# Roots for pairs of routed tiles, finished from step 5 on, and totals read straight from two PSUM banks

## The chip, the cores and the metric

The kernel runs on one core of a Trainium2 chip. The metric is the device time of one execution, in microseconds. Every time below comes from three timed runs of the kernel before and from one profiled execution of it.

## The reference

One transformer block on x of shape (2, 1024, 128): causal attention with 16 heads of 8, rotary embedding, a residual and a layer norm, then a mixture of experts with a residual and a second layer norm. The change lies in the last part:

```python
logits = x @ Wr                                   # 8 classes
probs = softmax(logits)
p, ind = top_k(probs, 2); only the best is used   # TOP_K - 1 = 1
acc = sum over j < 7 of swiglu(x, Wu[j], Wg[j], Wd[j]) * (ind == j)
out = 2.0 * p * acc + swiglu(x, Wu_s, Wg_s, Wd_s) # routed + shared expert
x = layernorm(x + out)                            # 2048 rows of 128, float32
```

A token whose best class is the eighth has no routed expert.

## The kernel before

The program has four stages, each a block of five engine programs written by hand: projections, row maxima, attention, experts. Every engine runs its program strictly in order, and semaphores are the only link between engines. Nothing is scheduled by a planner.

In the last stage (`experts`) the 2048 tokens are first ranked by class. GpSimd (POOL) scatters their rows by indirect DMA into a buffer in HBM in which each expert owns whole tiles of 128 rows; there are 22 such tiles (`ROUTED`). In parallel the shared expert's output plus the residual is made for all tokens (`sums`). For tokens without a routed expert this is all: their rows are normalised in four chunks and stored to the output as base rows (SP, `store_base`; VectorE's `base_rows` makes the chunks 2 and 3 in the steps given by `BASE_STEPS`). The rows of `sums`, with the token's weight as a last column, are scattered the same way and come back per tile as `sum_in`.

Then the 22 tiles go through a pipeline, one step each:

- TensorE (PE), step i: turn tile i+1 (`turn_tile`, L1172), gate and up of tile i (L1181), down of tile i-1 (`down`, L1190), which waits for the hidden of that tile and, before the change, for the copy of the y before it, since there is one PSUM bank for y.
- ScalarE: copy of the turned tile, copy of the next tile's expert weights, silu of the gate.
- VectorE, step i: hidden of tile i+1 (`make_hidden`, L1435), copy of y of tile i from PSUM (`copy_y`, L1442), and then the finishing of the tiles that `FINISH[i]` names. Finishing a tile is `tile_statistics` (total, L1449; batch-norm statistics, L1453 and L1455; variance plus epsilon, L1457) and `normalise_tile` (L1464), which waits for the inverse root and for a free buffer of four (`returned`).
- POOL: `root` (L1047) takes the variance to the power -1/2, `give_back` (L1052) sends the normalised rows of a tile to their tokens by indirect DMA. The first give-back must come after all base rows are stored, since it overwrites some of them.

Before the change `FINISH` spreads the 22 tiles over the steps 5 to 21, in the order of the tiles. VectorE normalises tile k-1 and then takes the statistics of tile k; POOL does root(i), then give_back(i-1).

Of the kernel before, what the change touches and what calls it, by code (L numbers as in the profile page):

```python
# [22 lines left out]
P = 128  # L23
# [5 lines left out]
N = B * T  # L29
# [24 lines left out]

SAFE_SCORE = 64.0
EARLY = NC_Q
Y_BUFS, OUT_BUFS = 8, 4
X_PORTIONS, SUM_PORTIONS = (0, 2, 8, 15, 22), (0, 4, 12, 22)
ACT_BASE, BASE_STEPS = 2, (1, 3)


FINISH_LAG = 5
FINISH = [[k for k in range(ROUTED)
           if FINISH_LAG + k * (ROUTED - 1 - FINISH_LAG) // (ROUTED - 1) == i] for i in range(ROUTED)]

# [832 lines left out]
def experts(nc, d, m, ctx):  # L898
# [9 lines left out]
    with ExitStack() as own:  # L908
# [6 lines left out]
        def sem(name):  # L915
# [9 lines left out]
        ps_proj = {EARLY: ps_wide[:, :], EARLY + 1: ps_h[:, :]}  # L925
        ps_rank = ps_h[:, 0:NT * E_ALL].rearrange("p (t e) -> p t e", t=NT)
        ps_tot = ps_wide[:, 0:E_ALL]
        attT, late_xT = sb("attT", [P, 2, QC]), sb("xT", [P, CHUNKS - EARLY, QC])
        xT = [m.xT[:, n, :] for n in range(EARLY)] + [late_xT[:, n, :] for n in range(CHUNKS - EARLY)]
        gate, shared_hT = sb("gate", [P, 2, QC]), sb("shared_hT", [P, 2, KB, QC])  # L930
        tileT = sb("tileT", [P, 2, P])
        hT = sb("hT", [P, 2, HID])
        w_now = m.v[:, :, :].rearrange("p n c -> p (n c)").rearrange("p (two h n) -> p two h n", two=2, h=2)
        y_sb = sb("y", [P, Y_BUFS, C])
# [5 lines left out]
        total, normal = sb("total", [P, 2, C]), sb("normal", [P, OUT_BUFS, C])  # L940
# [31 lines left out]
        totalled, tile_var_ready, tile_rooted = sem("totalled"), sem("tile_var"), sem("tile_rooted")  # L972
# [4 lines left out]
        down_ready, y_copied = sem("down_ready"), sem("y_copied")  # L977

        with nc.Block() as block:  # L979
            @block.sync  # L980
# [30 lines left out]
            @block.gpsimd  # L1011
            def _(pool):

                for n in range(EARLY, CHUNKS):
                    row_scales(pool, m, n, var_ready, n - EARLY + 1, scaled)

                pool.wait_ge(ctx.rows_filled, ctx.ROWS_FILLED)
                pool.wait_ge(slots_ready, 1)
                for t in range(NT):
                    pool.indirect_dma_start(  # L1020
                        out=d.rows[:, :], out_offset=bass.IndirectOffsetOnAxis(ap=slot_to[:, t:t + 1], axis=0),
                        in_=m.rows[:, t, :], in_offset=None).then_inc(scattered, 16)

                def base_scales(n):

                    chunk = slice(n * TPC, (n + 1) * TPC)
                    pool.wait_ge(base_var, n + 1)
                    pool.tensor_tensor(m.rstd[:, chunk], m.var[:, chunk], m.half[:, :], ALU.pow)\
                        .then_inc(base_scaled, 1)
                    pool.wait_ge(base_scaled, 2 * n + 1)  # L1030
                    pool.tensor_tensor(m.centre[:, chunk], m.centre[:, chunk], m.rstd[:, chunk], ALU.mult)\
                        .then_inc(base_scaled, 1)

                def scatter_sums(n):

                    pool.wait_ge(summed, n + 1)
                    if n == 0:
                        pool.wait_ge(weighted, 1)
                        pool.wait_ge(ctx.sums_filled, 2 * 16)
                    for t in range(n * TPC, (n + 1) * TPC):  # L1040
                        pool.indirect_dma_start(
                            out=d.sums[:, :], out_offset=bass.IndirectOffsetOnAxis(ap=slot_to[:, t:t + 1], axis=0),
                            in_=sums[:, t, :], in_offset=None).then_inc(sums_scattered, 16)

                def root(i):
                    pool.wait_ge(tile_var_ready, i + 1)
                    pool.tensor_tensor(tile_rstd[:, i:i + 1], tile_var[:, i:i + 1], m.half[:, 0:1], ALU.pow)\  # L1047
                        .then_inc(tile_rooted, 1)

                def give_back(i):  # L1050
                    pool.wait_ge(tile_normed, i + 1)
                    pool.indirect_dma_start(  # L1052
                        out=d.out_rows,
                        out_offset=bass.IndirectOffsetOnAxis(ap=ids_to[:, i:i + 1], axis=0),
                        in_=normal[:, i % OUT_BUFS, :], in_offset=None,
                        bounds_check=N - 1, oob_is_err=False).then_inc(returned[i % OUT_BUFS], 16)
# [12 lines left out]
                root(0)  # L1069
                pool.wait_ge(base_stored, 16 * CHUNKS)  # L1070
                for i in range(1, ROUTED):
                    root(i)
                    give_back(i - 1)
                give_back(ROUTED - 1)

            @block.tensor
            def _(pe):
# [223 lines left out]
            def _(dve):  # L1301
# [135 lines left out]

                def copy_y(i):
                    dve.wait_ge(down_ready, i + 1)
                    if i >= Y_BUFS:  # L1440
                        dve.wait_ge(totalled, i - Y_BUFS + 1)
                    dve.tensor_copy(y_sb[:, i % Y_BUFS, :], ps_y[:, 0, :]).then_inc(y_copied, 1)  # L1442

                def tile_statistics(i):

                    if i in SUM_PORTIONS:
                        dve.wait_ge(sum_loaded[SUM_PORTIONS.index(i)], 16)
                    dve.wait_ge(y_copied, i + 2)
                    dve.scalar_tensor_tensor(total[:, i % 2, :], y_sb[:, i % Y_BUFS, :],  # L1449
                                             sum_in[:, i, C:C + 1], sum_in[:, i, 0:C],  # L1450
                                             ALU.mult, ALU.add).then_inc(totalled, 1)
                    dve.wait_ge(totalled, i + 1)
                    dve.bn_stats(tile_bn[:, i, :], total[:, i % 2, :]).then_inc(dve_step, 1)  # L1453
# [3 lines left out]
                    dve.tensor_scalar(tile_var[:, i:i + 1], tile_stats[:, i, 1:2], EPS, None, ALU.add)\  # L1457
                        .then_inc(tile_var_ready, 1)

                def normalise_tile(i):  # L1460
                    dve.wait_ge(tile_rooted, i + 1)
                    if i >= OUT_BUFS:
                        dve.wait_ge(returned[i % OUT_BUFS], 16 * (i // OUT_BUFS))
                    dve.tensor_scalar(normal[:, i % OUT_BUFS, :], total[:, i % 2, :], tile_stats[:, i, 0:1],  # L1464
                                      tile_rstd[:, i:i + 1], ALU.subtract, ALU.mult).then_inc(tile_normed, 1)
# [134 lines left out]
```

## Time and profile before

| what | value |
|---|---|
| median of 3 runs | 310.5 us (309.58 to 310.62) |
| profiled execution | 310.46 us |
| its span in the profile | 308.4 us |
| PE busy | 264.7 us (86%) |
| ScalarE busy | 200.3 us (65%) |
| POOL busy | 160.9 us (52%) |
| VectorE busy | 130.7 us (42%) |
| granted TensorE clock, mean | 0.965 |

Busy shares are means over stages with different limits: PE and ScalarE fill the middle of the program (attention), while the last 45 us hold the finishing of the routed tiles. What a change in that stretch is worth has to be read from its own waits. The profiled execution's time is 2.06 us longer than its span.

### The profile page before, as it was taken

Reading aid. Unit: us, or ns where it says so; the run is one execution under the profiler, and the core shown is the slowest. Engines: PE = TensorE matmul, PEld = TensorE weight load, DVE = VectorE, ACT = ScalarE, POOL = GpSimd, SP = SyncE. Lnnn points to the kernel's source line nnn. Section 1 sums busy time; section 2 is a strip of 40 time slices with the busy share of each in tenths; the row PEclk is TensorE's granted clock in tenths of the full one; section 3 lists DMA queues with packets and bytes.
Section 4 is the critical chain, followed back from the end, with each engine's and each line's share of the span. In section 5 each row is a group of like instructions: output and inputs, shape, how many; then the busy total and the mean of one; then the engine's idle time right before and its main releaser. Section 6 shows DMA issues by size and latency. Waiting matters only on the chain. (4 is left out here: it accounts for less than half of the span.)

```text
span 308.4 us, 6072 instructions
## 1 busy us (share of the span) xinstructions
PE 264.7 (86%) x2176; PEld 155.3 (50%) x2176; DVE 130.7 (42%) x389; ACT 200.3 (65%) x257; POOL 160.9 (52%) x279
## 2 busy tenths in 40 slices
PE   4999258897979799999989879999989999999960
PEld 2355112332323235333323246667649999999950
DVE  0699600110202024532102028545454457887880
ACT  2011178999999999999999934521283666656610
POOL 5788521625243376546252403057778724777773
PEclk9999758999999999999999999999999999999995
DMA  5499998563939999603000000001176163010000
GB/s 141 157 369 381 300 316 323 153 225 101 285 72 231 52 225 101 139 2 133 6 2 2 0 2 0 0 32 56 51 153 186 53 178 107 21 33 23 26 8 0
DMA packets 37808, 35.82 MB, mean 116 GB/s; under 512 B 11173, under 2 KB 27432, under 8 KB 37779
## 3 DMA queue, kind: packets, MB, share of 16 engines
q1 hardware_dynamic: 36050, 32.38, 40.3%
q0 software_dynamic: 1728, 3.05, 3.0%
q8 instruction: 19, 0.31, 0.4%
q14 instruction: 11, 0.08, 0.1%
HBM read 20.03 MB, written 15.90 MB: 117 GB/s over the span
## 5 line engine op out<-in xcount | busy, mean ns | idle before, releaser
L759 ACT ACTIVATE p_sb<-ps_s 128x1024 f32<-128x1024 f32 x144 | 133.9, 1051 | 9.9 <-PE ps_s L686 9.3
L802 POOL TENSOR_SCALAR_AFFINE_SELECT p_sb<-p_sb 128x256 f32<-128x256 f32 x128 | 49.7, 407 | 78.3 <-ACT p_sb L759 75.8
L662 PE MATMUL ps_pv<-p_sb,v_st 128*32 128x512 f32 (+3 forms) x768 | 78.2, 502 | 0.6 <-POOL p_sb L802 0.5
L686 PE MATMUL ps_s<-qT,kT 32*128 32x512 f32 (+3 forms) x384 | 37.7, 423 | 20.3 <-ACT p_sb L759 16.5
L686 PEld LDWEIGHTS ps_s<-qT,kT 32*128 32x128 f32 x384 | 17.2, 188 | 67.7 <-ACT p_sb L759 53.8
L819 DVE COPY o_sb<-ps_pv 128x512 f32<-128x512 f32 x16 | 11.0, 690 | 67.5 <-PE ps_pv L662 67.5
L662 PEld LDWEIGHTS ps_pv<-p_sb,v_st 128*32 128x32 f32 x768 | 17.8, 109 | 25.6 <-issue 21.1
L1277 ACT ACTIVATE v<-w_ug 128x1024 f32 x22 | 23.3, 1057 | 5.8 <-issue 5.8
L1190 PE MATMUL ps_y<-w_d,ex_hT 128*128 x176 | 24.0, 279 | 1.9 <-DVE ex_y L1442 1.5
L1052 POOL DMA_INDIRECT out<-ex_normal,ex_ids_to x22 | 23.1, 1049 | 4.4 <-issue 4.4
L1232 ACT ACTIVATE ex_gate<-ps_g 128x512 f32<-128x512 f32 x16 | 9.5, 594 | 24.4 <-PE ps_g L1098 24.4
L1020 POOL DMA_INDIRECT expert_in<-rows,ex_slot_to x16 | 15.6, 973 | 15.2 <-DVE ex_slot_to L1401 10.7
L1181 PE MATMUL ps_g<-ex_tileT,v 128*128 128x128 f32 x176 | 23.3, 275 | 0.0
L1181 PE MATMUL ps_u<-ex_tileT,v 128*128 128x128 f32 x176 | 23.2, 275 | 0.0
L1190 PEld LDWEIGHTS ps_y<-w_d,ex_hT 128*128 128x128 f32 x176 | 21.4, 192 | 3.0 <-issue 3.0
L1181 PEld LDWEIGHTS ps_u<-ex_tileT,v 128*128 128x128 f32 x176 | 21.4, 192 | 0.0
L1181 PEld LDWEIGHTS ps_g<-ex_tileT,v 128*128 128x128 f32 x176 | 21.4, 192 | 0.0
L1047 POOL TENSOR_TENSOR ex_tile_rstd<-ex_tile_var,half 128x1 f32<-128x1 f32 x22 | 12.4, 565 | 15.2 <-DVE ex_tile_var L1457 12.1
L825 DVE RECIPROCAL inv<-ps_pv 128x16 f32<-128x16 f32 x16 | 4.1, 258 | 37.1 <-PE ps_pv L672 37.1
L1322 DVE TENSOR_TENSOR ex_shared_hT<-ps_u,ex_gate 128x512 f32<-128x512 f32 x16 | 11.0, 689 | 19.8 <-PE ps_u L1100 17.6
L1435 DVE TENSOR_TENSOR ex_hT<-ps_u,ex_gate 128x512 f32<-128x512 f32 x22 | 15.2, 691 | 8.3 <-ACT ex_gate L1267 7.2
L1263 ACT ACTIVATE ex_tileT<-ps_xe 128x128 f32<-128x128 f32 x22 | 6.1, 276 | 19.1 <-PE ps_xe L1172 19.0
(163 smaller groups left out, 365.3 us busy)
## 6 DMA issues: line engine op xcount, KB each, us to landing
qT<-q_parts SPq DMA_DIRECT2D x8, 512.0 KB, 4.8
kT<-k_parts SPq DMA_DIRECT2D x8, 512.0 KB, 6.3
q_parts<-parts SPq DMA_DIRECT2D x4, 512.0 KB, 5.3
k_parts<-parts SPq DMA_DIRECT2D x4, 512.0 KB, 6.3
w_ug<-in_L_ffn_Wu SPq DMA_DIRECT2D x1, 1792.0 KB, 10.5
w_ug<-in_L_ffn_Wg SPq DMA_DIRECT2D x1, 1792.0 KB, 10.8
expert_in<-zeros SPq DMA_DIRECT2D x1, 1408.0 KB, 15.9
sums<-zeros SPq DMA_DIRECT2D x1, 1408.0 KB, 16.0
```

What stands on the lines that cost most here:

```text
L662: mm = pe.matmul(ps_pv[q % 2][h * VW:(h + 1) * VW, q0:QC], m.v_st[b][:, kt, h, :], p_sb[:, slot, h, at:at + width], start=j in CHUNK_START ...
L686: mm = pe.matmul(ps_s[i % S_BUFS][:, h % 2, at:at + width], m.kT[b][rows, kt * P:(kt + 1) * P], m.qT[b][rows, c * QC + q0:(c + 1) * QC], s ...
L759: act.activation(p_sb[:, (it * GROUPS + j) % P_SLOTS, 2 * pair:2 * pair + 2, :], ps_s[i % S_BUFS][:, :, :], ACT.Exp, scale=SCALE)\
L802: pool.affine_select(out=heads[:, :, a:a + P], in_=heads[:, :, a:a + P], compare_op=ALU.is_ge, fill=0.0, base=0, pattern=[[0, 2], [1, P]], ...
L819: dve.tensor_copy(o_sb[:, :], ps_pv[q % 2][:, :]).then_inc(evacuated, 1)
L1020: pool.indirect_dma_start(out=d.rows[:, :], out_offset=bass.IndirectOffsetOnAxis(ap=slot_to[:, t:t + 1], axis=0), in_=m.rows[:, t, :], in_ ...
L1047: pool.tensor_tensor(tile_rstd[:, i:i + 1], tile_var[:, i:i + 1], m.half[:, 0:1], ALU.pow)\
L1052: pool.indirect_dma_start(out=d.out_rows, out_offset=bass.IndirectOffsetOnAxis(ap=ids_to[:, i:i + 1], axis=0), in_=normal[:, i % OUT_BUFS, ...
L1181: mm = pe.matmul(bank[par][:, k * P:(k + 1) * P], w_now[:, par, half, k * P:(k + 1) * P], tileT[:, par, :], start=True, stop=True)
L1190: mm = pe.matmul(ps_y[:, 0, :], hT[:, par, k * P:(k + 1) * P], m.w_d[:, expert_of(e_before), k, :].rearrange("p e n -> p (e n)"), start=k ...
L1277: act.activation(w_now[:, par, :, :], m.w_ug[:, of, :, :].rearrange("p e h n -> p (e h) n"), ACT.Copy).then_inc(w_copied, 1)
L1435: dve.tensor_tensor(hT[:, par, :], ps_u[par][:, :], gate[:, par, :], ALU.mult)\
```

## The change

Four things change in `experts`, all in the routed pipeline. The finishing of tiles follows a new table: tiles 7 to 21 are finished in their own step, and the older tiles 0 to 6 are put in between (`BACKLOG`), so the order of finishing is 0, 1, 2, 7, 3, 8, 9, 4, 10, 11, 5, 12, 13, 6, 14, 15 to 21 (`ORDER`; a position n in it is called position n below, and tiles are numbered as before). Roots are taken for two positions at a time (ten pairs, then the last two alone), and POOL does root(g) and then the two gives of that pair. Tiles 7 to 21 have no copy of y: their total reads PSUM, where y now has two banks in turn. And chunk 3 of the base rows is made one step later (step 4).

```diff
-Y_BUFS, OUT_BUFS = 8, 4
+OUT_BUFS = 4
-ACT_BASE, BASE_STEPS = 2, (1, 3)
+ACT_BASE, BASE_STEPS = 2, (1, 4)
-FINISH_LAG = 5
-FINISH = [[k for k in range(ROUTED)
-           if FINISH_LAG + k * (ROUTED - 1 - FINISH_LAG) // (ROUTED - 1) == i] for i in range(ROUTED)]
+DIRECT, TOTALS = 7, 8
+BACKLOG = {5: (0,), 6: (1,), 7: (2,), 8: (3,), 10: (4,), 12: (5,), 14: (6,)}
+FINISH = [list(BACKLOG.get(i, ())) + ([i] if i >= DIRECT else []) for i in range(ROUTED)]
+ORDER = [k for tiles in FINISH for k in tiles]
+GROUP_ENDS = [2, 4, 6, 8, 10, 12, 14, 16, 18, 20, 21, 22]
+GROUP_STARTS = [0] + GROUP_ENDS[:-1]
+def normal_order():
+    due, rooted, order = 0, 0, []
+    for n in range(ROUTED):
+        end = rooted if n >= ROUTED - 6 else min(due + 1, rooted)
+        order.append(list(range(due, end)))
+        due = end
+        if n + 1 in GROUP_ENDS:
+            rooted = n + 1
+    return order + [list(range(due, ROUTED))]
+NORMALISE = normal_order()
...
+        tile_y = (ps_y[:, 0, :], ps_h[:, 0:C])
...
-                def root(i):
-                    pool.wait_ge(tile_var_ready, i + 1)
-                    pool.tensor_tensor(tile_rstd[:, i:i + 1], tile_var[:, i:i + 1], m.half[:, 0:1], ALU.pow)\
-                        .then_inc(tile_rooted, 1)
+                def root(g):
+                    of = slice(GROUP_STARTS[g], GROUP_ENDS[g])
+                    pool.wait_ge(tile_measured, g + 1)
+                    pool.tensor_tensor(tile_rstd[:, of], tile_var[:, of], m.half[:, 0:of.stop - of.start], ALU.pow)\
+                        .then_inc(tile_rooted, 1)
...
-                for i in range(1, ROUTED):
-                    root(i)
-                    give_back(i - 1)
-                give_back(ROUTED - 1)
+                for g in range(len(GROUP_ENDS)):
+                    if g:
+                        root(g)
+                    for n in range(GROUP_STARTS[g], GROUP_ENDS[g]):
+                        give_back(n)
...
                     pe.wait_ge(hidden_ready, i + 3)
-                    pe.wait_ge(y_copied, i + 1)
+                    if i - 2 < DIRECT:
+                        pe.wait_ge(y_taken, max(i, 1))
+                    else:
+                        pe.wait_ge(totalled, ORDER.index(i - 2) + 1)
                     for k in range(KB):
-                        mm = pe.matmul(ps_y[:, 0, :], hT[:, par, k * P:(k + 1) * P],
+                        mm = pe.matmul(tile_y[i % 2], hT[:, par, k * P:(k + 1) * P],
...
-                    copy_y(i)
+                    if i < DIRECT:
+                        copy_y(i)
                     if i in BASE_STEPS:
                         base_rows(ACT_BASE + BASE_STEPS.index(i))
                     for k in FINISH[i]:
-                        if k >= 1:
-                            normalise_tile(k - 1)
-                        tile_statistics(k)
-                normalise_tile(ROUTED - 1)
+                        n = ORDER.index(k)
+                        tile_statistics(n)
+                        for done in NORMALISE[n]:
+                            normalise_tile(done)
+                for n in NORMALISE[ROUTED]:
+                    normalise_tile(n)
```

On POOL, where the give-backs begin, before (`ex_tile_rstd` is what a root writes, `ex_ids_to` the token numbers):

```order
L1067 CAST ex_ids_to<-ex_ids 128x22 [waits ex_ids_loaded]
L1047 TENSOR_TENSOR ex_tile_rstd<-ex_tile_var,half 128x1 [waits ex_tile_var,ex_ids_ready]
L1047 TENSOR_TENSOR ex_tile_rstd<-ex_tile_var,half 128x1 [waits ex_tile_var,ex_base_stored]
L1052 DMA out<-ex_normal,ex_ids_to 2048x128 [waits ex_tile_normed]
L1047 TENSOR_TENSOR ex_tile_rstd<-ex_tile_var,half 128x1 [waits ex_tile_var]
```

And the same place on POOL after the change:

```order
L1088 CAST ex_ids_to<-ex_ids 128x22 [waits ex_ids_loaded]
L1067 TENSOR_TENSOR ex_tile_rstd<-ex_tile_var,half 128x2 [waits ex_tile_measured,ex_ids_ready]
L1073 DMA out<-ex_normal,ex_ids_to 2048x128 [waits ex_tile_normed,ex_base_stored]
L1073 DMA out<-ex_normal,ex_ids_to 2048x128 [waits ex_tile_normed]
L1067 TENSOR_TENSOR ex_tile_rstd<-ex_tile_var,half 128x2 [waits ex_tile_measured]
L1073 DMA out<-ex_normal,ex_ids_to 2048x128 [waits ex_tile_normed] x2
```

A root used to stand ahead of the DMA of the tile before it; now it stands behind both DMAs of the pair before it, and the wait for the base rows has moved from the second root to the first DMA.

On VectorE, one step in the middle of the pipeline, before (from a hidden to the variance of a tile, with the copy of y and the normal of the tile before it):

```order
L1435 TENSOR_TENSOR ex_hT<-ps_u,ex_gate 128x512 [waits ex_gated,ex_up_ready]
L1442 COPY ex_y<-ps_y 128x128 [waits ex_totalled,ex_down_ready]
L1464 TENSOR_SCALAR ex_normal<-ex_total,ex_tile_stats,ex_tile_rstd 128x128 [waits ex_returned1,ex_tile_rooted]
L1449 SCALAR_TENSOR_TENSOR ex_total<-ex_y,parts 128x128 [waits ex_y_copied]
L1453 BN_STATS ex_tile_bn<-ex_total 128x6 [waits ex_totalled]
L1455 BN_AGGR ex_tile_stats<-ex_tile_bn 128x2 [waits ex_dve_step]
L1457 TENSOR_SCALAR ex_tile_var<-ex_tile_stats 128x1 [waits ex_dve_step]
```

And on VectorE after the change, from normal(6) at the end of step 10 to normal(7) in step 11 (the totals now lie in the tensor `att`):

```order
L1496 TENSOR_SCALAR ex_normal<-att,ex_tile_stats,ex_tile_rstd 128x128 [waits ex_returned2,ex_tile_rooted,ex_dve_step]
L1460 TENSOR_TENSOR ex_hT<-ps_u,ex_gate 128x512 [waits ex_gated,ex_up_ready]
L1480 SCALAR_TENSOR_TENSOR att<-ps_h,parts 128x128 [waits ex_tile_normed,ex_down_ready,ex_sum_loaded2]
L1483 BN_STATS ex_tile_bn<-att 128x6 [waits ex_totalled]
L1485 BN_AGGR ex_tile_stats<-ex_tile_bn 128x2 [waits ex_dve_step]
L1489 TENSOR_SCALAR ex_tile_var<-ex_tile_stats 128x2 [waits ex_dve_step]
L1496 TENSOR_SCALAR ex_normal<-att,ex_tile_stats,ex_tile_rstd 128x128 [waits ex_returned3,ex_tile_rooted]
```

The normal of the first position of a pair, which waits for the root, now stands ahead of the next hidden; the normal of the second stands behind the statistics that follow, and the variance is added for two positions at once.

The end of VectorE's program before, from the copy of y of tile 21 on:

```order
L1442 COPY ex_y<-ps_y 128x128 [waits ex_totalled,ex_down_ready]
L1464 TENSOR_SCALAR ex_normal<-ex_total,ex_tile_stats,ex_tile_rstd 128x128 [waits ex_returned0,ex_tile_rooted]
L1449 SCALAR_TENSOR_TENSOR ex_total<-ex_y,parts 128x128 [waits ex_y_copied]
L1453 BN_STATS ex_tile_bn<-ex_total 128x6 [waits ex_totalled]
L1455 BN_AGGR ex_tile_stats<-ex_tile_bn 128x2 [waits ex_dve_step]
L1457 TENSOR_SCALAR ex_tile_var<-ex_tile_stats 128x1 [waits ex_dve_step]
L1464 TENSOR_SCALAR ex_normal<-ex_total,ex_tile_stats,ex_tile_rstd 128x128 [waits ex_returned1,ex_tile_rooted]
```

And after the change, from the total of tile 20 on:

```order
L1480 SCALAR_TENSOR_TENSOR att<-ps_y,parts 128x128 [waits ex_tile_normed,ex_down_ready,ex_sum_loaded2]
L1483 BN_STATS ex_tile_bn<-att 128x6 [waits ex_totalled]
L1485 BN_AGGR ex_tile_stats<-ex_tile_bn 128x2 [waits ex_dve_step]
L1489 TENSOR_SCALAR ex_tile_var<-ex_tile_stats 128x1 [waits ex_dve_step]
L1496 TENSOR_SCALAR ex_normal<-att,ex_tile_stats,ex_tile_rstd 128x128 [waits ex_returned2,ex_tile_rooted]
L1496 TENSOR_SCALAR ex_normal<-att,ex_tile_stats,ex_tile_rstd 128x128 [waits ex_returned3,ex_tile_rooted]
L1480 SCALAR_TENSOR_TENSOR att<-ps_h,parts 128x128 [waits ex_tile_normed,ex_down_ready,ex_sum_loaded2]
...
L1496 TENSOR_SCALAR ex_normal<-att,ex_tile_stats,ex_tile_rstd 128x128 [waits ex_returned0,ex_tile_rooted]
L1496 TENSOR_SCALAR ex_normal<-att,ex_tile_stats,ex_tile_rstd 128x128 [waits ex_returned1,ex_tile_rooted]
```

Before, only the normals of the tiles 20 and 21 stood behind the last copy of y; now the normals of tiles 18 to 21 all stand behind the total of tile 20, the last two behind that of tile 21.

## Rows read from the trace of the kernel before

**Rows 1.** The profile's page: the span, and the chain that ended last by line.
```profile
span 308.4 us, 6072 instructions
...
POOL out L1052 7%; PE ps_y L1109 5%; POOL ex_tile_rstd L1047 4%; PE ps_g L1098 3%; PE ps_u L1100 3%; PE ps_g L1181 2%; PE ps_u L1181 2%; PE ps_y L1190 1%; PE ps_log L1124 1%; ACT x L1252 1%; ACT rows L893 1%; POOLq L979 1%; ACT v L1277 0%; POOL rstd L883 0%; PE ps_xe L1172 0%
```

**Rows 2.** The chain of waits from 257 to 303 us, shares by line.
```profile
by line: POOL out L1052 46.2%; issue 26.9%; POOL ex_tile_rstd L1047 25.8%; POOLq L979 3.5%; POOLq L1052 1.3%
```

**Rows 3.** Groups of instructions, 250 to 309 us: busy us, mean ns; idle before.
```profile
L1052 POOL DMA_INDIRECT out<-ex_normal,ex_ids_to x22 | 23.1, 1049 | 4.4 <-issue 4.4
...
L1047 POOL TENSOR_TENSOR ex_tile_rstd<-ex_tile_var,half 128x1 f32<-128x1 f32 x22 | 12.4, 565 | 15.2 <-DVE ex_tile_var L1457 12.1 <-DMA out<-x 3.0
```

**Rows 4.** The timeline of POOL at the first give-backs: start us, duration us, instruction [idle before].
```profile
257.48 0.55 POOL L1047 TENSOR_TENSOR ex_tile_rstd<-ex_tile_var,half 128x1 f32<-128x1 f32 x1 [3.03 <-DMA out<-x]
...
258.27 1.07 POOL L1052 DMA_INDIRECT out<-ex_normal,ex_ids_to  x1 [0.23 <-issue]
...
259.50 0.57 POOL L1047 TENSOR_TENSOR ex_tile_rstd<-ex_tile_var,half 128x1 f32<-128x1 f32 x1 [0.16 <-DVE ex_tile_var L1457]
```

**Rows 5.** The timeline of VectorE over one tile's finishing, one hidden and one copy.
```profile
258.07 0.35 DVE L1464 TENSOR_SCALAR ex_normal<-ex_total,ex_tile_stats,ex_tile_rstd 128x128 f32<-128x128 f32 x1 [1.43 <-POOL ex_tile_rstd L1047]
...
258.33 0.34 DVE L1449 SCALAR_TENSOR_TENSOR ex_total<-ex_y,parts 128x128 f32<-128x128 f32 x1
258.71 0.30 DVE L1453 BATCH_NORM_STATS2 ex_tile_bn<-ex_total 128x6 f32<-128x128 f32 x1
...
259.26 0.15 DVE L1457 TENSOR_SCALAR ex_tile_var<-ex_tile_stats 128x1 f32<-128x1 f32 x1
259.34 0.69 DVE L1435 TENSOR_TENSOR ex_hT<-ps_u,ex_gate 128x512 f32<-128x512 f32 x1
...
259.94 0.28 DVE L1442 COPY ex_y<-ps_y 128x128 f32<-128x128 f32 x1
```

**Rows 6.** The timeline of PE's turns, one down, two gates and one hidden.
```profile
235.36 0.14 PEld L1172 LDWEIGHTS ps_xe<-ident_f,parts 128*128 128x128 f32 x1
...
237.26 0.97 PEld L1190 LDWEIGHTS ps_y<-w_d,ex_hT 128*128 128x128 f32 x8
...
238.15 0.14 PEld L1172 LDWEIGHTS ps_xe<-ident_f,parts 128*128 128x128 f32 x1
...
240.11 0.58 ACT L1267 ACTIVATE ex_gate<-ps_g 128x512 f32<-128x512 f32 x1
...
240.79 0.69 DVE L1435 TENSOR_TENSOR ex_hT<-ps_u,ex_gate 128x512 f32<-128x512 f32 x1 [1.87 <-ACT ex_gate L1267]
...
256.77 0.58 ACT L1267 ACTIVATE ex_gate<-ps_g 128x512 f32<-128x512 f32 x1
...
290.75 0.14 PEld L1172 LDWEIGHTS ps_xe<-ident_f,parts 128*128 128x128 f32 x1
```

**Rows 7.** The timeline of PE: a down that waited for the copy of y.
```profile
260.48 1.15 PE L1190 MATMUL ps_y<-w_d,ex_hT 128*128 x8 [0.49 <-DVE ex_y L1442]
```

**Rows 8.** The timeline of POOL: one of sixteen DMAs in a row that scatter `sums`.
```profile
239.76 0.95 POOL L1041 DMA_INDIRECT sums<-ex_sums,ex_slot_to  x1 [0.30 <-issue]
```

**Rows 9.** The timeline of the end: total and root of tile 20, the last DMA.
```profile
297.32 0.34 DVE L1449 SCALAR_TENSOR_TENSOR ex_total<-ex_y,parts 128x128 f32<-128x128 f32 x1
...
298.49 0.57 POOL L1047 TENSOR_TENSOR ex_tile_rstd<-ex_tile_var,half 128x1 f32<-128x1 f32 x1 [0.48 <-DVE ex_tile_var L1457]
...
302.68 0.97 POOL L1052 DMA_INDIRECT out<-ex_normal,ex_ids_to  x1 [0.30 <-issue]
```

**Rows 10.** Instructions of two lines: duration ns min/median/max, first and last start us.
```profile
L1028 POOL TENSOR_TENSOR rstd<-var,half x4: 1011/1045/1051, 222.7 to 247.1; 128x4 f32<-128x4 f32 x4
...
L990 SPq DMA_DIRECT2D out<-x x4: 870/1268/1716, 228.2 to 251.9; - x4
```

**Rows 11.** The timeline of the first indirect DMA of the stage and the number it waits for.
```profile
201.43 0.17 DVE L1401 CAST ex_slot_to<-ex_slot 128x16 uint32<-128x16 f32 x1
...
202.51 1.22 POOL L1020 DMA_INDIRECT expert_in<-rows,ex_slot_to  x1 [10.66 <-DVE ex_slot_to L1401]
```

More of the change, by code:

```diff
@@ L933, in experts @@
         w_now = m.v[:, :, :].rearrange("p n c -> p (n c)").rearrange("p (two h n) -> p two h n", two=2, h=2)
-        y_sb = sb("y", [P, Y_BUFS, C])
+        y_sb = sb("y", [P, DIRECT, C])
         sums = sb("sums", [P, NT, C + 1])
@@ L939, in experts @@
                         .rearrange("p (t c) -> p t c", c=C + 1) for k in range(2))
-        total, normal = sb("total", [P, 2, C]), sb("normal", [P, OUT_BUFS, C])
+        total, normal = m.att[:, 0:TOTALS, :], sb("normal", [P, OUT_BUFS, C])
         tile_bn, tile_stats = sb("tile_bn", [P, ROUTED, 6]), sb("tile_stats", [P, ROUTED, 2])
@@ L971, in experts @@
         base_normed = [sem(f"base_normed{n}") for n in range(CHUNKS)]
-        totalled, tile_var_ready, tile_rooted = sem("totalled"), sem("tile_var"), sem("tile_rooted")
+        totalled, tile_measured, tile_rooted = sem("totalled"), sem("tile_measured"), sem("tile_rooted")
         tile_normed = sem("tile_normed")
@@ L976, in experts @@
         gated, hidden_ready, w_copied = sem("gated"), sem("hidden_ready"), sem("w_copied")
-        down_ready, y_copied = sem("down_ready"), sem("y_copied")
+        down_ready, y_taken = sem("down_ready"), sem("y_taken")
         with nc.Block() as block:
@@ L1043, in scatter_sums, with give_back @@
                             in_=sums[:, t, :], in_offset=None).then_inc(sums_scattered, 16)
-                def root(i):
-                    pool.wait_ge(tile_var_ready, i + 1)
-                    pool.tensor_tensor(tile_rstd[:, i:i + 1], tile_var[:, i:i + 1], m.half[:, 0:1], ALU.pow)\
+                def root(g):
+                    of = slice(GROUP_STARTS[g], GROUP_ENDS[g])
+                    pool.wait_ge(tile_measured, g + 1)
+                    pool.tensor_tensor(tile_rstd[:, of], tile_var[:, of], m.half[:, 0:of.stop - of.start], ALU.pow)\
                         .then_inc(tile_rooted, 1)
-                def give_back(i):
-                    pool.wait_ge(tile_normed, i + 1)
+                def give_back(n):
+                    i = ORDER[n]
+                    pool.wait_ge(tile_normed, n + 1)
                     pool.indirect_dma_start(
@@ L1054, in give_back @@
                         out_offset=bass.IndirectOffsetOnAxis(ap=ids_to[:, i:i + 1], axis=0),
-                        in_=normal[:, i % OUT_BUFS, :], in_offset=None,
-                        bounds_check=N - 1, oob_is_err=False).then_inc(returned[i % OUT_BUFS], 16)
+                        in_=normal[:, n % OUT_BUFS, :], in_offset=None,
+                        bounds_check=N - 1, oob_is_err=False).then_inc(returned[n % OUT_BUFS], 16)
                 base_scales(0)
@@ L1439, in copy_y @@
                     dve.wait_ge(down_ready, i + 1)
[L1440 to L1453, printed above, removed]
+                    dve.tensor_copy(y_sb[:, i, :], tile_y[i % 2]).then_inc(y_taken, 1)
@@ new lines, in tile_statistics @@
+                def tile_statistics(n):
+                    i = ORDER[n]
+                    portion = max(k for k in range(len(SUM_PORTIONS) - 1) if SUM_PORTIONS[k] <= i)
+                    dve.wait_ge(sum_loaded[portion], 16)
+                    if i < DIRECT:
+                        dve.wait_ge(y_taken, i + 2)
+                        y = y_sb[:, i, :]
+                    else:
+                        dve.wait_ge(down_ready, i + 1)
+                        y = tile_y[i % 2]
+                    if n >= TOTALS:
+                        dve.wait_ge(tile_normed, n - TOTALS + 1)
+                    dve.scalar_tensor_tensor(total[:, n % TOTALS, :], y, sum_in[:, i, C:C + 1],
+                                             sum_in[:, i, 0:C], ALU.mult, ALU.add).then_inc(totalled, 1)
+                    dve.wait_ge(totalled, n + 1)
+                    dve.bn_stats(tile_bn[:, i, :], total[:, n % TOTALS, :]).then_inc(dve_step, 1)
@@ L1454, in tile_statistics @@
                     dve.wait_ge(dve_step, step())
-                    dve.bn_aggr(tile_stats[:, i, :], tile_bn[:, i, :]).then_inc(dve_step, 1)
+                    dve.bn_aggr(tile_stats[:, n, :], tile_bn[:, i, :]).then_inc(dve_step, 1)
                     dve.wait_ge(dve_step, step())
[L1457 to L1465, printed above, removed]
+                    if n + 1 in GROUP_ENDS:
+                        of = slice(GROUP_STARTS[GROUP_ENDS.index(n + 1)], n + 1)
+                        dve.tensor_scalar(tile_var[:, of], tile_stats[:, of, 1], EPS, None, ALU.add)\
+                            .then_inc(tile_measured, 1)
@@ L1467, in _, with normalise_tile @@
+                def normalise_tile(n):
+                    dve.wait_ge(tile_rooted, next(g for g, end in enumerate(GROUP_ENDS) if n < end) + 1)
+                    if n >= OUT_BUFS:
+                        dve.wait_ge(returned[n % OUT_BUFS], 16 * (n // OUT_BUFS))
+                    dve.tensor_scalar(normal[:, n % OUT_BUFS, :], total[:, n % TOTALS, :], tile_stats[:, n, 0:1],
+                                      tile_rstd[:, n:n + 1], ALU.subtract, ALU.mult).then_inc(tile_normed, 1)
                 make_hidden(0, 0)
@@ L1469, in _ @@
                 dve.wait_ge(summed, CHUNKS)
-                dve.nop().then_inc(y_copied, 1)
+                dve.nop().then_inc(y_taken, 1)
                 base_statistics(CHUNKS - 1)
@@ L1483, in _ @@
                         make_hidden(i + 1, (i + 1) % 2)
-                    copy_y(i)
+                    if i < DIRECT:
+                        copy_y(i)
                     if i in BASE_STEPS:
```

## The prediction

> **What bounds the kernel now.** I read the chain of waits first, because it names the engine that ends the program. Over the whole span the longest single line of it is the indirect DMA that returns routed rows [rows 1]; inside 257 to 303 us it is almost all POOL: 46% returning DMA (L1052), 26% root (L1047), the rest POOL's own issue gaps [rows 2]. So the last 45 us are POOL's turn of root(i), give_back(i-1), 22 times; one root takes 0.565 us and one DMA 1.05 us on POOL [rows 3]. It starts when the base rows are stored: 257.48 [rows 4]. From there to the root at 298.49, tile 20's [rows 9], lie 19 tiles: 41.01 / 19 = 2.16 us a tile, 4.32 a pair.
>
> PE could go faster. Its turns stand at 235.36 and 238.15, a step of 2.79 us, and down starts at 237.26, 1.90 after the turn [rows 6]. Unhindered, the turn in step 20 would come at 235.36 + 19 x 2.79 = 288.37; it came at 290.75 [rows 6], 2.4 late, because down waited for the copy of y on VectorE [rows 7]. The program ends by POOL, and PE is 2.4 us behind its own pace.
>
> **The terms.** VectorE, start to start [rows 5]: normal to next 0.26 (258.07 to 258.33); a tile's four statistics instructions 1.01 (258.33 to 259.34), or 0.93 without the variance at 259.26; hidden 0.60 (259.34 to 259.94). A variance ends at 259.41 and POOL's root starts at 259.50 [rows 4, 5]: a woken POOL costs 0.09, so a DMA that must wait for a normal starts 0.35 + 0.09 = 0.44 after that normal's start. A root ends at 258.03 and its normal starts at 258.07: 0.04. DMA after DMA on POOL has 0.30 of issue between [rows 8]; with 1.05 that makes 1.35.
>
> Three prices are in no row. A root for **two columns**: one column is 0.565 [rows 3], four are 1.045 [rows 10]; a straight line gives 0.72, the ends are 0.57 and 1.05. A **total read from PSUM**: at least the 0.38 of today's (258.33 to 258.71 [rows 5]), at most that plus the 0.28 of a copy out of PSUM; I take 0.38, since the copy itself with its PSUM source is the shorter instruction. The **wake of a waiting DMA**: 0.09 as for the root, or 0.91, the distance from the end of slot_to at 201.60 to the first scatter at 202.51 [rows 11], which follows 10.7 us of idle POOL; I take 0.09, since a POOL in steady work is nearer to the root's rows.
>
> **What goes away.** Ten of 22 roots: POOL's own work for a pair falls from 2 x (0.57 + 0.20 + 1.05 + 0.30) = 4.24 to 0.72 + 0.20 + 2 x 1.35 = 3.62. Fifteen copies of y (0.28 each) and ten variances (0.08, from 259.26 to 259.34) leave VectorE [rows 5]: 5.0 us over the stretch. Down no longer waits for the copy before it, with two banks. None of this counts unless the waits around it allow it, and the order of instructions decides that.
>
> **What comes in.** Before, root(i) stood ahead of give_back(i-1), whose normal was long done: POOL never waited for a normal. Now root(g+1) stands behind both gives of pair g, and the second of them waits for normal(2g+1), which VectorE does only after the statistics of position 2g+3; normal(2g+2), in turn, waits in VectorE's queue for root(g+1), and with it everything queued there, the next hidden above all, for which PE waits. That is a closed loop between two in-order engines. By way of VectorE it is root, normal, statistics, normal, wake, DMA: 0.72 + 0.04 + 0.26 + 1.01 + 0.44 + 1.35 = 3.82 us a pair, and 4.42 where a hidden stands between the two normals. By way of POOL alone, whose first DMA of the pair also waits for its normal, it is 0.72 + 0.04 + 0.44 + 2 x 1.35 = 3.90. The longer of the two counts: 4.42 after roots 2, 3, 5 and 6, where the order has a hidden there, 3.90 after 1, 4 and 7, where it has none.
>
> Start: the gate ends at 256.77 + 0.58, hidden(8) starts 0.10 later at 257.45 (as 240.69 to 240.79) [rows 6], then 0.60, statistics of tile 2 0.93, normal(0) at 258.98, the first DMA at 259.42: 1.15 later than the 258.27 of before [rows 4]. Root(1) follows at 259.42 + 2 x 1.35 = 262.12. Base rows 3 move from step 3 to step 4; that costs nothing: the last store was issued at 251.9 [rows 10], behind the store ahead of it in SP's queue, and the rows would now be ready near 251.4; even a store 1.9 late (landing about 259.3) is hidden by the wait for normal(0).
>
> Middle: roots 2 to 8 at 266.02, 270.44, 274.86, 278.76, 283.18, 287.60, 291.50: seven pairs in 29.4 where before took 7 x 4.32 = 30.2. **The saved roots are eaten by the loop.** Hidden(16) stands behind the normal that waits for root 6: 283.18 + 0.72 + 0.04 + 0.26 = 284.20; down(16) starts 0.69 + 0.26 after that (0.26 as from the copy's end at 260.22 to 260.48 [rows 5, 7]), at 285.15, where PE's pace would have it at 235.36 + 16 x 2.79 + 1.90 = 281.90. PE is 3.25 late, somewhat more than before. Down(20): 285.15 + 4 x 2.79 = 296.31; its 8 matmuls take 1.15 and VectorE 0.05 more: total(20) at 297.51. Before: 297.32 [rows 9].
>
> End: normals 18 and 19 now come after the statistics of tile 20, and behind that total stand four gives and two single roots, each taking turns with VectorE: 1.01 + 0.44 (give 18) + 1.35 (19) + 1.35 + 0.57 + 0.04 + 0.44 (20) + 1.35 + 0.57 + 0.04 + 0.44 (21) = 7.60 us to the start of the last DMA. Before it was 302.68 - 297.32 = 5.36 [rows 9], with three gives. **2.24 us are lost in the tail.**
>
> Last DMA: 297.51 + 7.60 = 305.11 against 302.68. From there to the end of the span were 308.40 - 302.68 = 5.72: span 310.8. The profiled execution took 310.46 for a span of 308.4, so 2.06 more: **312.9 us**, against its own 310.46, which lies 0.04 below the median of 310.5.
>
> POOL's DMAs take 1.05 here but 0.95 in a stretch where VectorE has little to do [rows 3, 8]. The Trainium skill (SBUF — State Buffer, section "SBUF: two separate sides") says that VectorE and GpSimd share a port pair that one instruction holds to its end, a VectorE instruction with two SBUF inputs among them. A total with y in PSUM would then hold POOL less; if all of the 0.10 went, ten DMAs on the path (seven in the five loops ahead of down(16), three in the tail) would give 311.9 instead of 312.9. The rows don't separate this from the normals, which stay; the sum keeps 1.05.
>
> **Rivals.** *VectorE keeps up.* If no hidden is ever late, PE runs at its pace: total(20) at 281.90 + 11.16 + 1.20 = 294.26, the last DMA at 301.86, 309.6 us. This needs a loop of at most 3.72 a pair (1.5 tiles a step of 2.79); mine is 4.20 on average. For it: the cheapest prices (root 0.57, DMA 0.95, no wake) come to about 3.81 on average, so PE would be late by only some 1 us, and with the tail shortened by the same prices the time is about 310. Against it: all three must be cheap together, and the tail's order stays. *The wake is dear.* With 0.5 instead of 0.09, half way to 0.91, the five loops ahead of down(16) lose 2.05 and the tail's three waits 1.23: 316.2; with 0.91, 319.5. It decides against the forecast from about 0.3. Against it: 0.91 is the first indirect DMA after a long idle. *POOL's work is the bound*, the saved roots arriving in full: ten pairs at 3.62 and two singles at 2.12 less the first root, 39.5 from 259.42 on, put the last DMA's start near 297.6 and the time at 305.4; but that lets the last gives run ahead of their own tiles, whose total cannot come before 294.26, so it ends in the first rival unless the tail's seven hand-overs are cheaper than the rows say.
>
> **How the numbers follow.** A measurement here can tell 0.3% from no change: faster means below 309.6, slower above 311.4. Forecast, 311.4 to 314.6: 0.62. VectorE keeps up, in whole or in part, 309.0 to 311.4: 0.24, a third of it below 309.6. Dear wake, above 314.6: 0.12. POOL's work, below 309: 0.02. So faster 0.10, same 0.16, slower 0.74. The range takes in the first rival's 309.6, the two-column root at 1.05 (0.33 in five loops: 314.5), a PSUM total 0.28 dearer in the three loops with a hidden and the tail (314.0), and half of the dear wake: 309.6 to 315.6.
>
> **What would show it.** POOL's DMA waiting for a normal, at every even position by about 0.3 and most at the end; the waits of normal for root over twice their time of before; PE's down waiting for hidden in steps 13 and 17, not for y; first DMA near 259.4; about 7.6 us from tile 20's total to the last DMA. Wrong if the two-column root is under 0.6, if the DMAs start without waiting for normals, or if PE's turn in step 20 stands near 288.4.

## The result and the profile after

The changed kernel takes **317.04 us** (median; 316.65 to 318.72) where the kernel before, beside it, takes 310.56 (309.58 to 311.23): a ratio of 1.0215, 95% interval 1.0178 to 1.0252. It is slower, as forecast, but by 6.5 us and not by 2.4: 317.04 lies above the range of 309.6 to 315.6. The profiled execution is one of 316.66 us with a span of 314.9 (before: 310.46 and 308.4).

The waits come first, since the change is one of order. The view lists which engine waited for whom from 250 to 315 us: us in total, times, longest.

```profile
POOL out L1073 <- DVE ex_normal L1496: 20.4, 16, 2.5
...
DVE ex_normal L1496 <- POOL ex_tile_rstd L1067: 15.3, 10, 2.5
...
PE ps_y L1215 <- DVE ex_hT L1460: 4.4, 4, 1.8
```

The same view of the kernel before, 250 to 309 us:

```profile
POOL out L1052 <- issue: 4.4, 22, 0.3
...
DVE ex_normal L1464 <- POOL ex_tile_rstd L1047: 5.8, 8, 1.4
```

Before, no returning DMA waited for VectorE: all 22 had only issue ahead of them. Now 16 wait for a normal, 20.4 us in all, and the wait of the normals for a root has gone from 5.8 to 15.3 us. The two engines wait for each other in turn.

The groups by form, 250 to 315 us (instructions, busy us, mean ns, idle before), answer to [rows 3]:

```profile
L1073 POOL DMA_INDIRECT out<-ex_normal,ex_ids_to x22 | 22.3, 1012 | 22.2 <-DVE ex_normal L1496 20.4 <-issue 1.8
...
L1067 POOL TENSOR_TENSOR ex_tile_rstd<-ex_tile_var,half 128x2 f32<-128x2 f32 x10 | 7.4, 742 | 8.6 <-DVE ex_tile_var L1489 8.5
...
L1480 DVE SCALAR_TENSOR_TENSOR att<-ps_y,parts 128x128 f32<-128x128 f32 x7 | 2.4, 345 | 0.3 <-PE ps_y L1215 0.3
L1480 DVE SCALAR_TENSOR_TENSOR att<-ex_y,parts 128x128 f32<-128x128 f32 x7 | 2.4, 343 | 0.0
```

Nothing that runs has become dear. A root for two columns takes 0.742 us (0.72 was taken), a total from PSUM 345 ns against 343 from SBUF, a DMA 1.01 against 1.05. What is dear is the idle time ahead of the DMAs. The timeline of POOL and VectorE at the first pairs shows one such wait closely (start us, duration us, instruction, idle time before it):

```profile
258.94 0.35 DVE L1496 TENSOR_SCALAR ex_normal<-att,ex_tile_stats,ex_tile_rstd 128x128 f32<-128x128 f32 x1
...
260.21 1.05 POOL L1073 DMA_INDIRECT out<-ex_normal,ex_ids_to  x1 [2.50 <-DVE ex_normal L1496]
261.56 0.98 POOL L1073 DMA_INDIRECT out<-ex_normal,ex_ids_to  x1 [0.30 <-issue]
262.54 0.76 POOL L1067 TENSOR_TENSOR ex_tile_rstd<-ex_tile_var,half 128x2 f32<-128x2 f32 x1
263.40 0.35 DVE L1496 TENSOR_SCALAR ex_normal<-att,ex_tile_stats,ex_tile_rstd 128x128 f32<-128x128 f32 x1 [1.46 <-POOL ex_tile_rstd L1067]
...
264.56 1.04 POOL L1073 DMA_INDIRECT out<-ex_normal,ex_ids_to  x1 [1.26 <-DVE ex_normal L1496]
```

The normal that starts at 263.40 ends at 263.75, and the DMA that waited for it starts at 264.56: **0.81 later**. For the first, 258.94 + 0.35 = 259.29 to 260.21 is 0.92. The forecast had 0.09 there. One more thing reads off these rows: a root after a DMA starts at the DMA's end (261.56 + 0.98 = 262.54), without the 0.30 of issue that the forecast laid between.

Why the kernel before paid only some 0.2 us of it stands in the chain of waits of its end, 300 to 303 us (start us, us, what):

```profile
300.47 0.03 POOLq L1052
...
300.52 0.57 POOL ex_tile_rstd L1047
301.09 0.19 issue
301.28 0.25 POOL out L1052
```

and in that of the changed kernel, 304 to 310 us:

```profile
304.58 0.60 POOL ex_tile_rstd L1067
305.18 0.03 issue
305.20 0.36 DVE ex_normal L1496
...
305.58 0.03 POOLq L1073
305.61 0.74 issue
306.36 1.03 POOL out L1073
```

POOLq is POOL's sequencer, at work on the DMA's line once nothing holds it. In both kernels the DMA starts some 0.8 us after that (300.47 to 301.28, 305.58 to 306.36). Before, a root ran in those 0.8 us, because the rows for the DMA were ready already. Now the sequencer waits for the normal first, and the 0.74 us of issue lie bare.

### The profile page after: what moved, and what is told of

Its sections match the earlier page's. It is cut to its first block and busy times, and to the rows that moved or that the text cites. A ratio compares the mean times of both kernels' runs of the same rounds, so it can differ in the third digit from the quotient of the medians.

```text
span 314.9 us, 6044 instructions
## 1 busy us (share of the span) xinstructions
PE 264.7 (84%) x2176; PEld 155.2 (49%) x2176; DVE 126.2 (40%) x364; ACT 200.3 (64%) x257; POOL 156.2 (50%) x269
## 5 line engine op out<-in xcount | busy, mean ns | idle before, releaser
L704 PE MATMUL ps_s<-qT,kT 32*128 32x512 f32 (+3 forms) x384 | 38.0, 427 | 20.4 <-ACT p_sb L777 16.3
L1073 POOL DMA_INDIRECT out<-ex_normal,ex_ids_to x22 | 22.3, 1012 | 22.2 <-DVE ex_normal L1496 20.4
L1060 POOL DMA_INDIRECT sums<-ex_sums,ex_slot_to x16 | 15.5, 968 | 5.0 <-issue 5.0
L1215 PE MATMUL ps_y<-w_d,ex_hT 128*128 x88 | 12.0, 280 | 4.4 <-DVE ex_hT L1460 4.4
L1131 PEld LDWEIGHTS ps_y<-w_d,ex_shared_hT 128*128 128x128 f32 x128 | 14.8, 192 | 1.4 <-issue 1.0
## 6 DMA issues: line engine op xcount, KB each, us to landing
w_ug<-in_L_ffn_Wg SPq DMA_DIRECT2D x1, 1792.0 KB, 10.8
sums<-zeros SPq DMA_DIRECT2D x1, 1408.0 KB, 14.5
```

The lines of the kernel that those rows point to most:

```text
L704: mm = pe.matmul(ps_s[i % S_BUFS][:, h % 2, at:at + width], m.kT[b][rows, kt * P:(kt + 1) * P], m.qT[b][rows, c * QC + q0:(c + 1) * QC], s ...
L1060: pool.indirect_dma_start(out=d.sums[:, :], out_offset=bass.IndirectOffsetOnAxis(ap=slot_to[:, t:t + 1], axis=0), in_=sums[:, t, :], in_of ...
L1073: pool.indirect_dma_start(out=d.out_rows, out_offset=bass.IndirectOffsetOnAxis(ap=ids_to[:, i:i + 1], axis=0), in_=normal[:, n % OUT_BUFS, ...
L1131: mm = pe.matmul(ps_y[:, t, :], shared_hT[:, n % 2, k, t * P:(t + 1) * P], m.w_d[:, SHARED, k, :], start=k == 0, stop=k == KB - 1)
L1215: mm = pe.matmul(tile_y[i % 2], hT[:, par, k * P:(k + 1) * P], m.w_d[:, expert_of(e_before), k, :].rearrange("p e n -> p (e n)"), start=k ...
```

## The experiments

Three theories. **Front**: an indirect DMA needs about 0.8 us on POOL between its release and its start; work that stands ahead of it in POOL's queue hides that, and the new order has it wait in front of the empty queue. **Pairs**: finishing in pairs as such is too coarse, or the order behind the gives costs by the turns taken alone, whatever a wake costs. **Wake**: POOL is slow to come out of any wait.

**Pairs kept, the root put ahead of the gives.** The changed kernel with one line moved in POOL's loop:

```diff
                 for g in range(len(GROUP_ENDS)):
-                    if g:
-                        root(g)
+                    if g + 1 < len(GROUP_ENDS):
+                        root(g + 1)
                     for n in range(GROUP_STARTS[g], GROUP_ENDS[g]):
                         give_back(n)
```

> The changed kernel with one thing moved: on POOL the root of pair g+1 stands ahead of the two DMAs of pair g, as a root stood ahead of the DMA of the tile before it in the kernel before. Theory F (the front): a returning DMA needs about 0.8 us on POOL between the release of its wait and its start (0.92 and 0.81 us in the trace after the change), and before the change this ran under the root ahead of it. Moved like this no DMA waits for a normal in the middle, PE keeps its step of 2.79 us, the total of tile 20 starts near 294.3 and the last DMA near 301: 308 to 309.5 us. Theory P (the pairs): roots for two positions tie two tiles together, so that normals come late whatever POOL's order is: 314 us or more, with VectorE's normals still waiting over 12 us for roots.

Measured: 307.96 us (307.05 to 308.98) against 310.58, ratio 0.9921, interval 0.9893 to 0.995, at the lower end of what F gave. The same roots, DMAs and totals as in the changed kernel, in another order on one engine, take 9.1 us less. The waits of this kernel, 250 to 306 us, and POOL's timeline over one pair:

```profile
POOL out L1073 <- issue: 5.5, 22, 0.3
...
DVE ex_normal L1496 <- POOL ex_tile_rstd L1067: 2.6, 1, 2.6
```

```profile
270.46 0.74 POOL L1067 TENSOR_TENSOR ex_tile_rstd<-ex_tile_var,half 128x2 f32<-128x2 f32 x1
271.40 1.03 POOL L1073 DMA_INDIRECT out<-ex_normal,ex_ids_to  x1 [0.19 <-issue]
272.74 0.97 POOL L1073 DMA_INDIRECT out<-ex_normal,ex_ids_to  x1 [0.30 <-issue]
273.94 0.76 POOL L1067 TENSOR_TENSOR ex_tile_rstd<-ex_tile_var,half 128x2 f32<-128x2 f32 x1 [0.24 <-DVE ex_tile_var L1489]
```

No DMA waits for a normal any more, and the normals waited for a root once only. Behind a root the DMA has 0.19 of issue ahead of it instead of 0.74 or more. So pairs are not what costs.

**The same with single roots.** One line more, so that a group is one tile:

```diff
-GROUP_ENDS = [2, 4, 6, 8, 10, 12, 14, 16, 18, 20, 21, 22]
+GROUP_ENDS = list(range(1, ROUTED + 1))
```

> As the run with the pairs' roots ahead, but with a root for every position alone (22 roots), each ahead of the DMA of the position before it. F: 307 to 308.5 us, since the last DMAs follow their tiles more closely, and the 10 saved roots are worth nothing. P: this one is fast (309 or less) and the run with pairs slow.

Measured: **306.2 us** (305.21 to 307.21), ratio 0.9862, interval 0.9816 to 0.9907: the fastest of all, 4.4 us under the kernel before, 10.8 under the changed one and 0.8 under the lowest that F gave. It has ten roots more than the pairs and still is not slower; by the medians it is 1.8 us faster, though the two intervals overlap. From the first turn of PE's tiles to the start of the last DMA (which leaves out differences of earlier stages) there are 64.17 us here and 65.87 with pairs. With the roots ahead, the ten that pairs save were worth nothing. The chain of waits shows why: from 284.91 to 294.30 it is nothing but PE, and POOL comes in with the root of tile 20 alone:

```profile
293.39 0.91 PE ps_y L1215 x8
...
294.38 0.36 DVE att L1480
...
295.55 0.25 POOL ex_tile_rstd L1067
295.80 0.74 issue
296.54 0.53 POOL out L1073
...
297.61 0.58 POOL ex_tile_rstd L1067
```

PE is now the bound up to tile 20. By the same measure the kernel before takes 67.32 us, so this version gains 3.15; the last experiment below parts off what the second bank brings of it.

**The kernel before, made to wait.** Nothing but the order of POOL's loop is changed, so that each DMA stands right behind its own root:

```diff
                 pool.wait_ge(base_stored, 16 * CHUNKS)
+                give_back(0)
                 for i in range(1, ROUTED):
                     root(i)
-                    give_back(i - 1)
-                give_back(ROUTED - 1)
+                    give_back(i)
```

> The kernel before with one thing moved: on POOL the DMA of tile i stands right behind the root of tile i, so it waits for the normal that this root releases. Nothing else of the change is in it. F: a tile costs root 0.57, hand-over 0.04, normal 0.35, front 0.83, DMA 1.04 = 2.83 us in a row, 22 of them from 257.5: last DMA near 317.8, 325 us. If a waiting DMA only cost the 0.09 us that a waiting root costs: 2.1 us a tile and 310 to 312 us.

Measured: 325.06 us (one run), 14.5 above the 310.58 of the kernel before beside it. Waits, 250 to 322 us:

```profile
POOL out L1052 <- DVE ex_normal L1464: 25.0, 21, 1.2
DVE ex_normal L1464 <- POOL ex_tile_rstd L1047: 21.9, 22, 3.4
```

A DMA that waits for its normal right behind its root waits 25.0 / 21 = 1.19 us, also without the change's banks, totals and groups. The cost belongs to the order, not to the rest of the edit.

**A small instruction between the wait and the DMA.** The changed kernel, with a product of four columns (its result is not used) ahead of each DMA:

```diff
+        cover = sb("cover", [P, ROUTED, TPC])
...
                     pool.wait_ge(tile_normed, n + 1)
+                    pool.tensor_tensor(cover[:, n, :], m.half[:, :], m.half[:, :], ALU.mult)
                     pool.indirect_dma_start(
```

> The changed kernel with a small POOL instruction (128x4 product, 0.20 us in the trace of before) between the wait for the normal and the DMA. Theory W (the wake): a POOL that sat waiting is slow only for what comes first; then the small instruction starts about 0.1 us after the normal's end as a root does, the DMA 0.2 after it, 0.5 in all instead of 0.85, and the time falls to about 314. F, where the 0.8 us belong to the DMA itself and run beside the small instruction: DMA starts 0.85 to 1.0 us after the normal's end, 316.5 to 318.5 us.

Measured: 317.78 us (one run). The timeline at one pair:

```profile
268.44 0.35 DVE L1498 TENSOR_SCALAR ex_normal<-att,ex_tile_stats,ex_tile_rstd 128x128 f32<-128x128 f32 x1 [1.44 <-POOL ex_tile_rstd L1068]
...
268.87 0.20 POOL L1074 TENSOR_TENSOR ex_cover<-half 128x4 f32<-128x4 f32 x1 [0.52 <-DVE ex_normal L1498]
269.60 1.03 POOL L1075 DMA_INDIRECT out<-ex_normal,ex_ids_to  x1 [0.54 <-issue]
```

The normal ends at 268.79. The small product starts 0.08 later, which is the wake that the forecast took from the root; the DMA starts at 269.60, 0.81 after the normal, with or without the product. POOL wakes quickly; the DMA alone needs the 0.8 us, and the small instruction runs inside them, as a root does in the kernel before.

**Single roots behind.** The changed kernel's order, one tile a group (the line of the second experiment alone):

```diff
-GROUP_ENDS = [2, 4, 6, 8, 10, 12, 14, 16, 18, 20, 21, 22]
+GROUP_ENDS = list(range(1, ROUTED + 1))
```

> The changed kernel's order on POOL, in which each root stands behind the DMAs ahead of it and each DMA waits for its normal, but with a root for every position alone. With the run of single roots ahead, this changes only the order on POOL. F: each of 22 DMAs shows its front, 0.58 + 0.04 + 0.35 + 0.83 + 1.04 = 2.84 us a tile: near 325 us, about 19 us above the run with the roots ahead. P, by which the pairs are what is slow: without them 310 us or less.

Measured: 325.17 us (one run).

```profile
295.02 1.03 POOL L1073 DMA_INDIRECT out<-ex_normal,ex_ids_to  x1 [1.19 <-DVE ex_normal L1496]
...
297.85 1.03 POOL L1073 DMA_INDIRECT out<-ex_normal,ex_ids_to  x1 [1.19 <-DVE ex_normal L1496]
```

297.85 - 295.02 = 2.83 us a tile, where the kernel before took 2.16. Against the second experiment only POOL's order differs: 325.17 - 306.2 = 19.0 us. Not all of that is the front. Where POOL sets the pace in the second experiment, a tile takes 1.83 us, with 0.18 of issue between root and DMA:

```profile
264.23 1.03 POOL L1073 DMA_INDIRECT out<-ex_normal,ex_ids_to  x1 [0.18 <-issue]
...
266.06 1.03 POOL L1073 DMA_INDIRECT out<-ex_normal,ex_ids_to  x1 [0.18 <-issue]
```

The 1.19 that stand in that place here are 0.38 for the turn by way of the normal and 0.81 of front. So of the 1.0 us a tile between the two runs, about 0.6 is front that lies bare, and 0.4 is the turn itself, a cost that the forecast had counted. In the order of the change pairs help a great deal (317.04 against 325.17), since they pay the front once for two tiles where the second normal is done in time; they help against a cost that the order itself brings in.

**Two banks alone.** The kernel before, with y in two banks by turns; copies, roots and POOL's order stay:

```diff
+        tile_y = (ps_y[:, 0, :], ps_h[:, 0:C])
...
-                    pe.wait_ge(y_copied, i + 1)
+                    pe.wait_ge(y_copied, max(i, 1))
...
-                        mm = pe.matmul(ps_y[:, 0, :], hT[:, par, k * P:(k + 1) * P],
+                        mm = pe.matmul(tile_y[i % 2], hT[:, par, k * P:(k + 1) * P],
...
-                    dve.tensor_copy(y_sb[:, i % Y_BUFS, :], ps_y[:, 0, :]).then_inc(y_copied, 1)
+                    dve.tensor_copy(y_sb[:, i % Y_BUFS, :], tile_y[i % 2]).then_inc(y_copied, 1)
```

> The kernel before with only the second PSUM bank for y: the copies stay, the order of finishing and POOL's program stay, but PE's down waits for the copy of two tiles before. F: PE's lateness of 2.4 us at the turn of step 20 goes to under 1.5, but the program ends by the loop of root, normal and statistics between VectorE and POOL, which is untouched: 309.5 to 310.6 us, no change to speak of. If PE's wait for the copy held the end: 308.2 us, all of the 2.4.

Measured: 309.24 us (306.97 to 310.97), ratio 0.9953, interval 0.9917 to 0.999. PE's turn and the last DMA:

```profile
289.01 0.14 PEld L1173 LDWEIGHTS ps_xe<-ident_f,parts 128*128 128x128 f32 x1
...
300.78 0.97 POOL L1053 DMA_INDIRECT out<-ex_normal,ex_ids_to  x1 [0.30 <-issue]
```

The turn in step 20 is 1.5 us behind PE's own pace (its first turn is at 234.49, and 234.49 + 19 x 2.79 = 287.50), where before it was 2.4. Both figures miss what F gave by a little (309.24 for 309.5 to 310.6, 1.5 for under 1.5). From the first turn to the last DMA are 66.29 us against 67.32. So the second bank is worth about 1 of the 3.15 us; the rest, the copies left out among it, was not taken apart further. The interval ends just below 1.

## Why the prediction was right in direction and wrong in size

**The closed loop: right, at each place.** The forecast gave 4.42 us a pair where a hidden stands between the two normals (after roots 2, 3, 5 and 6) and 3.90 elsewhere. Roots 1 to 8 start at 262.54, 266.88, 271.74, 276.69, 281.00, 285.85, 290.70 and 295.00: 4.34, 4.86, 4.95, 4.31, 4.85, 4.85, 4.30. Long and short periods come in the order forecast, and each is 0.4 to 0.5 longer.

**The step that failed: the wake of a waiting DMA.** The forecast had two rows for it, 0.09 from a root and 0.91 from the first scatter [rows 11], and took 0.09, on the ground that a POOL in steady work is nearer to the root's rows. It should have asked which row was of the same instruction in the same situation: the scatter is the one indirect DMA in the trace of before that sat waiting for another engine, and how long POOL had idled was not what made it dear (0.91 after 10.66 us of idle there, 0.81 after 1.26 here). Measured: 0.81 and 0.92. The forecast's own rival, the dear wake, with 319.5 at 0.91 and a chance of 0.12, is what happened in size and place, though not POOL's waking is dear (0.08 in the fourth experiment) but the DMA's own front. The time stayed under 319.5 above all because a second term of the sum was too large: the root that follows a DMA has no 0.30 of issue ahead of it. In a period of the short kind these leave +0.72 for the wake, -0.37 for the root that follows, and +0.06 for the hand-over from root to normal (0.10 from 263.30 to 263.40, against 0.04): +0.4.

**Start.** The first normal was forecast at 258.98 and came at 258.94, the first DMA at 259.42 and 260.21; root 1 at 262.12 and 262.54.

**PE.** Down(16) was forecast at 285.15 and stands at 287.79, behind a hidden that came late as described:

```profile
286.69 0.35 DVE L1496 TENSOR_SCALAR ex_normal<-att,ex_tile_stats,ex_tile_rstd 128x128 f32<-128x128 f32 x1 [1.83 <-POOL ex_tile_rstd L1067]
286.95 0.68 DVE L1460 TENSOR_TENSOR ex_hT<-ps_u,ex_gate 128x512 f32<-128x512 f32 x1
...
287.79 1.15 PE L1215 MATMUL ps_y<-w_d,ex_hT 128*128 x8 [1.80 <-DVE ex_hT L1460]
...
300.08 0.35 DVE L1480 SCALAR_TENSOR_TENSOR att<-ps_y,parts 128x128 f32<-128x128 f32 x1 [0.26 <-PE ps_y L1215]
```

The normal waits for the root, the hidden for its turn behind the normal, PE for the hidden: the step is right, and the 2.64 us come from the first 0.42 and five periods that together take 23.31 (262.54 to 285.85) instead of 21.06. PE's long waits stand where the forecast had them, in steps 13 and 17 (1.79 and 1.80 us); two more of 0.4 came in steps 11 and 15. Tile 20's total comes at 300.08 for 297.51, late by about the same amount.

**The tail: more turns, right; their price, no.** From that total to the last DMA 7.60 us were forecast (before 5.36); it took 309.19 - 300.08 = 9.11:

```profile
301.10 0.60 DVE L1496 TENSOR_SCALAR ex_normal<-att,ex_tile_stats,ex_tile_rstd 128x128 f32<-128x128 f32 x2
302.25 1.04 POOL L1073 DMA_INDIRECT out<-ex_normal,ex_ids_to  x1 [2.18 <-DVE ex_normal L1496]
303.59 0.97 POOL L1073 DMA_INDIRECT out<-ex_normal,ex_ids_to  x1 [0.30 <-issue]
304.58 0.59 POOL L1067 TENSOR_TENSOR ex_tile_rstd<-ex_tile_var,half 128x1 f32<-128x1 f32 x1
306.36 1.03 POOL L1073 DMA_INDIRECT out<-ex_normal,ex_ids_to  x1 [1.19 <-DVE ex_normal L1496]
307.42 0.58 POOL L1067 TENSOR_TENSOR ex_tile_rstd<-ex_tile_var,half 128x1 f32<-128x1 f32 x1
309.19 1.03 POOL L1073 DMA_INDIRECT out<-ex_normal,ex_ids_to  x1 [1.19 <-DVE ex_normal L1496]
```

Three times a DMA starts 1.15 or 1.16 us after a normal's start instead of 0.44 (301.10 to 302.25, 305.20 to 306.36, 308.04 to 309.19): +2.14. Two roots behind DMAs save 0.36 and 0.29. That is +1.49 of the 1.51.

**The sum.** The last DMA was forecast at 305.11 and started at 309.19: 4.08 late, 2.57 from the loops and the start, 1.51 from the tail. From there to the end are 5.71 us (5.72 forecast), and from span to time 1.76 (2.06). 312.9 + 4.08 - 0.31 = 316.67, against the profiled 316.66.

**Right as said:** the two-column root near the straight line, the total from PSUM at the price of one from SBUF, the base rows in step 4 at no cost (no root or DMA waits for them), and saved work on POOL that the loop eats. **Wrong as said:** the waits of DMAs for normals "by about 0.3"; most are 1.25 (1.19 at the two singles), or 0.83 where the DMA is the second of its pair.

**A row read wrongly.** The forecast held a DMA's 1.05 against the 0.95 of [rows 8], "where VectorE has little to do", and weighed a rule for it: VectorE and GpSimd share a port pair that one instruction holds to its end (the Trainium skill, SBUF — State Buffer, section "SBUF: two separate sides"). With y in PSUM the DMAs' mean did fall from 1.049 to 1.012 us, but the rows name something else: what stands ahead on POOL. The DMA of [rows 8] follows a DMA; the two of those sixteen that follow a plain instruction (225.79 and 237.16) took 1.03. In the changed kernel ten DMAs follow a DMA and took 0.98 on average, twelve follow a root and took 1.04. With single roots ahead and y in PSUM, DMAs behind a root took 1.035, where before they took 1.053. So at most some 0.02 us a DMA is left for the port, and no run here shows that it is the port.

**Left open.** What the 0.8 us are made of isn't in the records: they hold the sequencer's step and then "issue". One mark lies inside: in the chain of the changed kernel the sequencer is at the line of the next DMA at 302.03, 0.55 us after its step for the DMA of tile 18 (301.48), which starts at 302.25. Other orders of POOL's queue than the two, behind the gives and ahead of them, weren't tried.

## What to carry to other kernels

On an engine that issues indirect DMAs, put independent work, such as the next tile's root, between the release of a DMA's data and the DMA: here it hid some 0.6 of the 0.8 us each time, and with the turn for the normal, which it hid too, the other order cost up to 19 us over 22 tiles. When an operation is made to wait that never waited before, price the wait by a row in which this same operation waited, even if the row looks like an exception; a row of another operation on the same engine says little. And instructions saved on an engine can be worth nothing where it takes turns with another, as the ten roots were here: look at the turns first.

## What the runs showed that was not expected

An indirect DMA on POOL starts 0.8 us after the release of its wait, while a plain instruction on the same engine starts after 0.08; the two stand one after the other in the fourth experiment (268.87 and 269.60, after a normal that ended at 268.79). The Trainium skill (DMA: Bandwidth & Descriptors, section "Anatomy of one DMA — SWDGE (gpsimd) path") puts the sequencer's dispatch of a DMA on this path at about 50 ns and calls the generation of descriptors small and variable. For the indirect DMAs here the trace doesn't agree: 0.74 us of issue, and 1.03 us of POOL behind it, for the rows of one tile. The measurement decides.

A root's time grows by less than its columns: 0.565 us for one [rows 3], 0.742 for two in the changed kernel, 1.045 for four [rows 10]. So a pair saves 0.39 us of POOL's work, which is less than half of what one bare front costs.
